# Attention kernel: half of the transposed mask and the inverse roots' small operations on GpSimd, loop written out

### What does this kernel compute?

```python
def attention_layer(x, adj):            # the second layer, cut
    qkv = (x @ w_qkv).reshape(b, n, 3, H, hd).transpose(2, 0, 3, 1, 4)
    q, k, v = (qkv[0], qkv[1], qkv[2])
    attn = jnp.einsum('bhnd,bhmd->bhnm', q, k) * scale
    attn = jnp.where(adj[None, None] == 0, -jnp.inf, attn)
    attn = jax.nn.softmax(attn, axis=-1)
    o = jnp.einsum('bhnm,bhmd->bhnd', attn, v).transpose(0, 2, 1, 3).reshape(b, n, d)
    o = o @ w_proj + b_proj
    return o + (layernorm(o) * ln_gamma + ln_beta)

x = layernorm(x + gcn(x, adj))          # norm_adj @ (x @ weight) + bias
x = layernorm(x + attention_layer(x, adj))
```

### Which lines change?

The transposed mask is split by blocks of keys. For the first two of four blocks (m < 2) the mask matmul is left out, and after the exponential GpSimd multiplies the bits of each 128x512 tile of pt, taken as int32, by 0 or 1 in place; the weighing waits for that product. For the other two blocks the mask matmul stays. Variance plus epsilon and the Newton step of all three inverse roots go from VectorE to GpSimd, as four operations with a semaphore wait between them. The hardware loop is written out: every step is straight code. In GpSimd's slots the masks stand between the roots and the additions.

```diff
--- before.py
+++ after.py
@@ -24,7 +24,7 @@
 
 
 
-    f32, f32r, bf16 = mybir.dt.float32, mybir.dt.float32r, mybir.dt.bfloat16
+    f32, f32r, bf16, i32 = mybir.dt.float32, mybir.dt.float32r, mybir.dt.bfloat16, mybir.dt.int32
     ALU, ACT, AX = mybir.AluOpType, mybir.ActivationFunctionType, mybir.AxisListType
 
     B, N, D = x.shape
@@ -46,7 +46,7 @@
     UNITS = TILES // 2
     ST_BANKS = 3
     MS_RING, PT_RING = 4, 4
-    LN1_STEPS, LN2_STEPS = 12, 34
+    LN1_STEPS, LN2_STEPS = 8, 26
     LOADS = 3 * 16
 
     x_v = x.rearrange("b (t p) i -> b p t i", p=P)
@@ -92,7 +92,8 @@
 
         at_hi, at_lo = (sb(f"at_{p}", [P, T, N], f32r) for p in ("hi", "lo"))
         negmask = sb("negmask", [P, T, N], bf16)
-        negmask_t = sb("negmask_t", [P, T, N], bf16)
+        keep_t = sb("keep_t", [P, T // 2, N], i32)
+        negmask_t = sb("negmask_t", [P, T // 2, N], bf16)
         ident_b = sb("ident_b", [P, P], bf16)
         wg_hi, wg_lo = (sb(f"wg_{p}", [P, C, D], f32r) for p in ("hi", "lo"))
         wq_hi, wq_lo = (sb(f"wq_{p}", [P, C, 3 * D], f32r) for p in ("hi", "lo"))
@@ -156,24 +157,22 @@
         row_exp, ln_sum_set, p_exp, ot_hi_set = (
             sem(n) for n in ("row_exp", "ln_sum_set", "p_exp", "ot_hi_set"))
         ln1_root, ln2_root = sem("ln1_root"), sem("ln2_root")
+        var_set, rstd_set = ([sem(f"{s}_set{n}") for n in range(3)] for s in ("var", "rstd"))
+        newton_step = sem("newton_step")
 
         x_hi_set, x_split, z_lo_set, yt_lo_set, qk_lo_set, ot_lo_set = (
             sem(n) for n in ("x_hi_set", "x_split", "z_lo_set", "yt_lo_set", "qk_lo_set", "ot_lo_set"))
         row_max, c_step, c_rows_set, ln1_step, y_set, ln2_step, res_set = (
             sem(n) for n in ("row_max", "c_step", "c_rows_set", "ln1_step", "y_set", "ln2_step", "res_set"))
-        yb_set, xb_set = sem("yb_set"), sem("xb_set")
+        xb_set = sem("xb_set")
+        yb_set, p_masked = sem("yb_set"), sem("p_masked")
 
         block = ctx.enter_context(nc.Block())
 
         def run(eng, step):
 
 
-            for i in range(-2, 4):
-                step(i)
-            with eng.Fori(0, (B - 6) // 2) as r:
-                step((r, 4))
-                step((r, 5))
-            for i in range(B - 2, B + 2):
+            for i in range(-2, B + 2):
                 step(i)
 
         def ahead(eng, value):
@@ -438,11 +437,12 @@
                         h = g * J + 2 * p + n
                         bank, before = st_bank(u, n)
                         wait(pe, p_exp, upto(2 * UNITS, b, before + 1))
-                        nc.tensor.matmul(ps[:, bank, :], ident_b[:, :], negmask_t[:, m, :], start=True, stop=False)
+                        if m >= T // 2:
+                            nc.tensor.matmul(ps[:, bank, :], ident_b[:, :], negmask_t[:, m - T // 2, :], start=True, stop=False)
                         if u % (2 * T) == 0 and n == 0:
                             pe.wait_ge(c_loaded[g], upto(32, b, 32))
                         nc.tensor.matmul(ps[:, bank, :], k_stack[parity(b)][0:KC, h, m * P:(m + 1) * P],
-                                         q_stack[parity(b)][0:KC, h, :], start=False, stop=True).then_inc(st_made, 1)
+                                         q_stack[parity(b)][0:KC, h, :], start=m < T // 2, stop=True).then_inc(st_made, 1)
 
             def weigh(b, g, m):
 
@@ -450,7 +450,10 @@
                     if m == 0:
                         wait(pe, ot_lo_set, upto(G, b, g))
                         pe.wait_ge(v_set, upto(2, b, 2))
-                    pe.wait_ge(p_exp, upto(2 * UNITS, b, 2 * (g * 2 * T + 2 * m + 2)))
+                    if m < T // 2:
+                        pe.wait_ge(p_masked, upto(UNITS, b, 2 * (g * T + 2 * m + 2)))
+                    else:
+                        pe.wait_ge(p_exp, upto(2 * UNITS, b, 2 * (g * 2 * T + 2 * m + 2)))
                     for j in range(J):
                         u = 2 * m + j // 2
                         h = g * J + j
@@ -563,10 +566,8 @@
             def inverse_root(b, n):
 
                 if live(b):
-                    step_sem, root_sem, steps, k, per, at = (
-                        (ln1_step, ln1_root, LN1_STEPS, 9, 2, 0), (ln2_step, ln2_root, LN2_STEPS, 9, 4, 0),
-                        (ln2_step, ln2_root, LN2_STEPS, 31, 4, 2))[n]
-                    act.wait_ge(step_sem, upto(steps, b, k))
+                    root_sem, per, at = ((ln1_root, 2, 0), (ln2_root, 4, 0), (ln2_root, 4, 2))[n]
+                    act.wait_ge(var_set[n], upto(1, b, 1))
                     nc.scalar.activation(root[n][:, :], var_eps[n][:, :], ACT.Ln).then_inc(root_sem, 1)
                     act.wait_ge(root_sem, upto(per, b, at + 1))
                     nc.scalar.activation(root[n][:, :], root[n][:, :], ACT.Exp, scale=-0.5).then_inc(root_sem, 1)
@@ -638,7 +639,8 @@
             dve.wait_ge(ident_made, 2)
             nc.vector.tensor_copy(ident_b[:, :], ident[:, :])
             dve.wait_ge(adj_t_made, 1)
-            nc.vector.tensor_scalar(negmask_t[:, :, :], ps[:, 0:4, :], 0.0, NEG, ALU.is_equal, ALU.mult)
+            nc.vector.tensor_scalar(keep_t[:, :, :], ps[:, 0:T // 2, :], 0.0, None, ALU.not_equal)
+            nc.vector.tensor_scalar(negmask_t[:, :, :], ps[:, T // 2:T, :], 0.0, NEG, ALU.is_equal, ALU.mult)
             dve.wait_ge(row_t_made, 1)
             for m in range(T):
                 nc.vector.tensor_scalar(at_hi[:, m, :], ps[:, 4 + m, :], d_inv[:, m:m + 1], None,
@@ -675,7 +677,7 @@
 
                 if live(b):
                     dve.wait_ge(proj_sum, upto(2, b, h + 1))
-                    wait(dve, ln2_step, upto(LN2_STEPS, minus(b, 1), 21))
+                    wait(dve, ln2_step, upto(LN2_STEPS, minus(b, 1), 17))
                     tiles = slice(2 * h, 2 * h + 2)
                     nc.vector.tensor_tensor(o[:, tiles, :], ps[:, misc_bank(h), :].rearrange("p (t d) -> p t d", d=D),
                                             bias_p[:, :].unsqueeze(1).to_broadcast([P, 2, D]), ALU.add).then_inc(o_set, 1)
@@ -750,21 +752,6 @@
                 dve.wait_ge(chain, given)
                 for t in range(T):
                     nc.vector.bn_aggr(mean_var[n][:, t, :], stats[n][:, t, :]).then_inc(chain, 1)
-                dve.wait_ge(chain, upto(per, b, k + T))
-                nc.vector.tensor_scalar_add(var_eps[n][:, :], mean_var[n][:, :, 1], EPS).then_inc(chain, 1)
-
-            def newton(n, chain, per, b, k, root_sem, root_value):
-
-                dve.wait_ge(root_sem, root_value)
-                nc.vector.tensor_tensor(rstd[n][:, :], root[n][:, :], root[n][:, :], ALU.mult).then_inc(chain, 1)
-                dve.wait_ge(chain, upto(per, b, k + 1))
-                nc.vector.scalar_tensor_tensor(rstd[n][:, :], rstd[n][:, :], -0.5, var_eps[n][:, :], ALU.mult,
-                                               ALU.mult).then_inc(chain, 1)
-                dve.wait_ge(chain, upto(per, b, k + 2))
-                nc.vector.scalar_tensor_tensor(rstd[n][:, :], rstd[n][:, :], 1.5, root[n][:, :], ALU.add,
-                                               ALU.mult).then_inc(chain, 1)
-                dve.wait_ge(chain, upto(per, b, k + 3))
-
             def ln1_stats(b, h):
                 if live(b):
                     dve.wait_ge(r_set, upto(2, b, h + 1))
@@ -774,7 +761,7 @@
 
             def ln1_finish(b):
                 if live(b):
-                    newton(0, ln1_step, LN1_STEPS, b, 9, ln1_root, upto(2, b, 2))
+                    dve.wait_ge(rstd_set[0], upto(1, b, 1))
                     for t in range(T):
                         tile = y[:, parity(b), t, :]
                         nc.vector.tensor_scalar(tile, tile, mean_var[0][:, t, 0:1], rstd[0][:, t:t + 1], ALU.subtract,
@@ -787,14 +774,11 @@
                     if h == 1:
                         finish_stats(1, ln2_step, LN2_STEPS, b, T)
 
-            def ln2_rstd(b):
-                if live(b):
-                    newton(1, ln2_step, LN2_STEPS, b, 9, ln2_root, upto(4, b, 2))
-
             def ln2_add(b, h):
 
                 if live(b):
                     if h == 0:
+                        dve.wait_ge(rstd_set[1], upto(1, b, 1))
                         wait(dve, stored, upto(16, b, 0))
                     for n in range(2):
                         t = 2 * h + n
@@ -802,14 +786,14 @@
                                                        ALU.subtract, ALU.mult).then_inc(ln2_step, 1)
                     for n in range(2):
                         t = 2 * h + n
-                        dve.wait_ge(ln2_step, upto(LN2_STEPS, b, 12 + 5 * h + n + 1))
+                        dve.wait_ge(ln2_step, upto(LN2_STEPS, b, 8 + 5 * h + n + 1))
                         nc.vector.scalar_tensor_tensor(res[:, t, :], res[:, t, :], rstd[1][:, t:t + 1], o[:, t, :],
                                                        ALU.mult, ALU.add).then_inc(ln2_step, 1)
 
             def ln2_residual(b, h):
 
                 if live(b):
```

(60 more changed lines are left out.)

### Where does the old version spend its time?

How to read it: one execution, slowest core, us unless ns; L and a number is a source line. 1 busy time by engine, 2 the same in 40 slices (tenths; PEclk the granted TensorE clock), 3 DMA queues, 4 the chain that set the end, 5 groups by cost and what they waited for, 6 DMA issues and landing times.

```text
span 979.4 us, 17561 instructions
## 1 busy us (share of the span) xinstructions
PE 883.4 (90%) x4672; PEld 546.2 (56%) x4672; DVE 787.1 (80%) x2393; ACT 752.8 (77%) x1869; POOL 96.9 (10%) x82
## 2 busy tenths in 40 slices
PE   2576899999999999899999999899998999999882
PEld 2465656556565656566555665556565566645431
DVE  7438785889888888789877898888878898887867
ACT  2115898888888888788878888788868888899971
POOL 6102020110110111010110111011011111000100
PEclk9976999999999999999999999999999999999997
DMA  4073927255554536256562626455461645555001
GB/s 129 28 102 60 124 42 89 46 80 84 77 97 71 87 60 88 58 65 98 76 98 46 89 53 91 72 76 97 70 83 43 88 77 66 87 66 88 1 23 43
DMA packets 48857, 71.42 MB, mean 73 GB/s; under 512 B 4992, under 2 KB 23424, under 8 KB 48768
## 3 DMA queue, kind: packets, MB, share of 16 engines
q1 hardware_dynamic: 48768, 70.54, 47.1%
HBM read 11.27 MB, written 8.39 MB: 20 GB/s over the span
## 4 chain that ended last, share of the span: by engine, by line
PE 52%; DVE 7%; issue 5%; ACT 5%; DVEq 0%; DMA 0%; ACTq 0%; SPq 0%
PE ps L293 15%; PE ps L457 8%; PE ps L441 7%; PE ps L421 7%; PE ps L444 7%; PE ps L324 6%; ACT neg_s L554 2%; DVE neg_s L737 2%; ACT pt L546 1%; DVE y L780 1%; DVE stats L744 1%; DVE yt_lo L684 1%; ACT yt_hi L515 1%; DVE res L801 0%; PE ps L429 0%
## 5 line engine op out<-in xcount | busy, mean ns | idle before, releaser
L554 ACT ACTIVATE neg_s<-neg_s,neg_max 128x512 f32<-128x512 f32 x512 | 368.7, 723 | 69.3 <-DVE neg_max L737 49.5
L737 DVE CUSTOM_DVE_ANT_0 neg_s<-ps,negmask 128x512 f32<-128x512 f32 x512 | 332.7, 686 | 76.7 <-issue 38.4
L546 ACT ACTIVATE pt<-ps 128x512 f32<-128x512 f32 x512 | 274.7, 591 | 22.4 <-PE ps L444 22.4
L444 PE MATMUL ps<-q_stack,k_stack 98*128 98x512 f32 x512 | 269.5, 583 | 2.4 <-DMA q_stack<-c_rows 2.3
L441 PE MATMUL ps<-negmask_t,ident_b 128*128 128x512 bf16 x512 | 199.4, 389 | 15.2 <-ACT pt L546 15.2
L421 PE MATMUL ps<-k_stack,q_stack 96*128 96x512 f32 x512 | 172.4, 411 | 9.2 <-DVE neg_max L737 6.9
L457 PE MATMUL ps<-pt,v 128*32 128x512 f32 x1024 | 139.7, 619 | 0.0
L421 PEld LDWEIGHTS ps<-k_stack,q_stack 96*128 96x128 f32 x512 | 98.0, 192 | 42.9 <-DVE neg_max L737 17.4
L441 PEld LDWEIGHTS ps<-negmask_t,ident_b 128*128 128x128 bf16 x512 | 49.4, 96 | 128.7 <-issue 83.2
L444 PEld LDWEIGHTS ps<-q_stack,k_stack 98*128 98x128 f32 x512 | 102.6, 200 | 3.6 <-DMA q_stack<-c_rows 3.0
L554 ACT ACTIVATION_READ_ACCUMULATOR neg_s<-neg_s,neg_max 128x1 f32 x512 | 100.5, 196 | 0.0
(11 more groups left out here) (94 smaller groups left out, 1371.1 us busy)
## 6 DMA issues: line engine op xcount, KB each, us to landing
q_stack<-stage_hi SPq DMA_DIRECT2D x64, 256.0 KB, 6.9
k_stack<-stage_hi SPq DMA_DIRECT2D x64, 256.0 KB, 8.1
x_raw<-in_x SPq DMA_DIRECT2D x32, 256.0 KB, 3.2
q_stack<-stage_lo SPq DMA_DIRECT2D x32, 256.0 KB, 5.6
k_stack<-stage_lo SPq DMA_DIRECT2D x32, 256.0 KB, 9.8
out<-res SPq DMA_DIRECT2D x16, 512.0 KB, 3.2
pt<-in_adj SPq DMA_DIRECT2D x1, 1024.0 KB, 5.1
q_stack<-c_rows SPq DMA_DIRECT2D x64, 8.0 KB, 1.8
```

Source lines behind the costliest of these rows:

```text
L444: nc.tensor.matmul(ps[:, bank, :], k_stack[parity(b)][0:KC, h, m * P:(m + 1) * P], q_stack[parity(b)][0:KC, h, :], start=False, stop=True) ...
L546: nc.scalar.activation(pt[:, u % PT_RING, n, :], ps[:, st_bank(u, n)[0], :], ACT.Exp).then_inc(p_exp, 1)
L554: nc.scalar.activation(neg_s[:, k % MS_RING, :], neg_s[:, k % MS_RING, :], ACT.Exp, bias=neg_max[:, parity(b), col], scale=-1.0, accum_out ...
L737: nc.vector.tensor_tensor_reduce(out=neg_s[:, k % MS_RING, :], in0=ps[:, SA + (k if k < 4 else k + 1 if k < 20 else k + 2) % 2, :], in1=ne ...
```

### What were the times without the change?

| | |
|---|---|
| time, median of 3 | 982.56 us (981.89 to 983.21) |
| the profiled execution | 981.39 us, span 979.4 us |
| TensorE (PE) busy | 883.4 us, 90% |
| VectorE (DVE) busy | 787.1 us, 80% |
| ScalarE (ACT) busy | 752.8 us, 77% |
| GpSimd (POOL) busy | 96.9 us, 10% |
| granted TensorE clock, mean | 0.971 |
| chain that ended last | PE 52%, DVE 7%, issue 5%, ACT 5% of the span |

### What did the forecast say?

TensorE, busy 90% of the span, was taken to bound the kernel, with VectorE (80%) and ScalarE (77%) close behind. The terms summed as 982.6 - 26 - 3 - 14 + 5 = 944 us, range 922 to 976.

### Did it help?

The edit cost 0.53% of the run time.

The changed kernel takes 988.14 us (median of 6, 986.38 to 990.11) against 983.13 us for the kernel before: ratio 1.0053, 95% interval 1.0037 to 1.007. It is slower by 5 us; 944 us had been forecast.

The account below looks back on a forecast made before the run.

Parts of the forecast that it names:

- TensorE's relief: 256 of TensorE's 512 mask matmuls removed, 172 ns each, 44 us of work; 60% counted, a gain of 26 us.
- The loop's turns: Turns of the hardware loop removed, where ScalarE sat idle and TensorE stood still with it; a gain of 14 us.
- The roots' small operations: Four small VectorE operations per inverse root, 48 times, 31 us, moved to GpSimd with a longer round trip; 3 us net gain.
- GpSimd's products: 256 added 128x512 products at 1.29 us, barely fitting their slots; 5 us charged for ScalarE and VectorE waiting behind GpSimd's order.
- The rival named: Integer product takes 2.6 us, eight need 21 us where four slots give 14; about 1,035 us; chance of slower 0.14.

### Why was the prediction wrong?

**Main cause.** While a GpSimd product of 128x512 runs, a VectorE instruction with two inputs in SBUF, or a `tensor_scalar` or cast from one SBUF tile to another, stands until the product's end. A product takes 1.29 us, and there are 256. In the changed kernel this stretched four groups of VectorE instructions from 410-515 ns to 568-851 ns in the mean, 70 us in all, and moved VectorE from 787 to 824 us busy although 31 us had been taken from it. With everything changed but the products left out (and with them half of the transposed mask) the kernel took 941.65 us (ratio 0.9579); with them 988.14 us (1.0053). In a kernel with its roots on VectorE, products that wrote into spare tiles and that nobody waited for took the time from 950.9 to 997.9 us, real ones to 999.4 us.

The Trainium skill states this in its page "SBUF — State Buffer", section "Who interferes with whom": VectorE and GpSimd share one pair of ports under an exclusive lock, taken for a whole instruction, by a GpSimd instruction on one side and on the other by a VectorE instruction in a mode that uses both ports or, where the GpSimd instruction reads SBUF, with two SBUF inputs; one with at most one SBUF input outside those modes doesn't contend. By that rule, the trace agrees: in the changed kernel the subtraction with two SBUF inputs took 1399 ns against 426, the `tensor_scalar` and the cast from SBUF 1364 and 885 ns against 402 and 284 (mean of those that began during a GpSimd instruction, median of the others), while the batch statistics (one SBUF input, 412 to 417 ns) and the mask-and-maximum (PSUM and one SBUF input, 686 ns) didn't change. The price in this kernel is 47 us for 326 us of products.

The terms of the prediction, one by one:

- *TensorE's relief: 26 us.* The prediction took 44 us of work off TensorE and counted 60% of it. Mechanism right, size too high. With half of the mask left out and nothing paid for it, the written-out kernel went from 966.4 to 950.9 us (0.9837 to 0.9677), 16 us. TensorE's busy time fell by 36 us, not 44, and 20 us of that became idle time, so 45% came back. The 60% was a guess. That ScalarE and VectorE, at 78% and 82% of the written-out kernel's span, are what holds the rest is likely but not shown; the granted clock, 0.973 with the whole mask and 0.959 with half of it, may have taken a part.
- *The loop's turns: 14 us.* Right: the kernel before with its loop written out and nothing else gained 16 us, and no cost of longer code showed.
- *The roots' small operations: 3 us net.* Too low: with half of the mask left out and no products, their move to GpSimd took the time from 950.9 to 941.7 us, about 10 us (0.9677 to 0.9579), and VectorE's wait for GpSimd's result was then a few microseconds (2.7 and 3.0 us before two groups). Beside products it is worth about 11 us too (999.4 with the roots on VectorE, 988.1 on GpSimd); there the small operations on VectorE met the products, the second of the Newton step with a mean of 795 ns instead of 162. On GpSimd they are five operations of about 0.2 us each, not four.
- *GpSimd's products: 5 us for queueing.* This is the step that failed: the prediction charged 5 us, for engines that wait behind GpSimd's order, and the products cost 47 us. The price of one was right (1.29 us forecast, 1295 ns measured), and that they would fit into their slots too: the loads and matmuls of the weighing waited 1.4 us in all for a product. But the sum asked only whether GpSimd had the time and who waits for its result. It didn't ask whom GpSimd slows by running. The kernel before already had the evidence: its split's subtraction has a mean of 515 ns where the other group means of that size are 410 to 480, and the six of its 64 that began during a GpSimd addition took 1382 ns against 426 for the rest. Nine of its 64 casts took 1184 ns in the mean against 287.
- *The rival named, a product twice as dear that overfills its slots,* didn't occur. The time ended on the other side by a way that wasn't in the prediction.

Put together in ratios: -1.6% for the loop, -1.6% for TensorE, -1.0% for the roots, +4.7% for the products, which makes +0.5%; forecast were -1.4, -2.6, -0.3 and +0.5%. Each figure is the step from one kernel to the next of a single chain, so that the sum comes out is no proof; with the other order of the last two, products before roots, the products cost 4.9% and the roots give 1.2%.

A smaller part of the products' 47 us is real waiting, at the end where the pipeline drains. From the last addition of beta to the end the changed kernel takes 985.7 - 926.5 = 59.2 us; before it was 979.4 - 926.8 = 52.6 us, with the roots on GpSimd but no products 53.7 us, and with products but the roots on VectorE 54.2 us. So it takes both. Up to that addition the products had cost 40 us (926.5 against 886.3 us), a batch's step mostly taking 55.0 us instead of 52.1 to 52.6. The chain of waits of the changed kernel runs through GpSimd at the end:

```profile
944.62 0.61 ACT pt L549
945.30 5.00 POOL pt L893 x4
950.98 0.59 ACT pt L549
951.64 2.50 POOL pt L893 x2
955.18 2.88 DVE res L785 x2
```

Four products, then ScalarE (its exponential stands behind a root whose variance GpSimd adds up only after the fourth product, at 950.38 us), two more products, and then a VectorE instruction that had stood idle for 6.1 us for that root. These are about 6 us. How much of the rest is VectorE's own lateness, and how much the engines that it feeds then lose among themselves, wasn't separated further.

### What carries over to other kernels?

GpSimd's idle time isn't free: before work goes there, list the VectorE instructions that will run beside it and ask of each how many inputs it has in SBUF. Here those with two, and the `tensor_scalar` and the cast between SBUF tiles, stood still, a four-element one about as long as a large one; those that read PSUM, and the batch statistics with their one SBUF input, ran beside products unharmed. It shows as a group with a high mean and a median that hasn't moved. If the work must go to GpSimd, shorter instructions helped a little here (1%), and so did letting the small serial chains go with it (1%); placing it beside VectorE's PSUM work is a guess that no run tried. The changes that paid without a product were the written-out loop (16 us) and the roots' move (about 10 us, measured with half of the mask left out). The two together with the whole mask on TensorE, by these numbers the likely better kernel, weren't run.

### What did the runs show of the hardware that wasn't expected?

- A VectorE operation of four elements per partition went from 162 to 1210 ns in the 29 of 48 cases in which a GpSimd product was running.
- The hold-up goes both ways. In the changed kernel the 13 additions of the bias on GpSimd that began during the split's subtraction on VectorE took 1473 ns (median), and the 28 products that began during one of VectorE's large casts or normalisations 1338 ns, against 1289 ns for the 226 products that met neither. GpSimd's means hardly move (1290 to 1295 ns for the products) because only 30 of the 256 began during such an instruction, and these last under 0.5 us.
- Where GpSimd instructions followed each other without a gap, a waiting VectorE operation was now and then passed over: one of four elements stood for 3.95 us, through five further products of 128x256.
- Cutting a 128x512 GpSimd product (1290 ns) into two of 128x256 (744 ns each) costs GpSimd 15% and shortened the total by 1% (997.9 to 988.0 us, in two sets of runs).
- An int32 product on GpSimd costs the same as a float addition of that shape: 1295 and 1292 ns.
- Each turn of a hardware loop of two long steps cost about 3.7 us (58.1 us for a step across a turn, 54.4 us for one inside it); straight code of the same steps ran at 54.4 to 54.6 us.
